# First stage of a graph layer: x loads and statistics ahead of the weight products and edge tables

## The chip, the cores and the metric

The kernel runs on one core of a Trainium2 chip. The metric is device time in microseconds, from the start to the end of one execution, as the median of several runs. The names of the engines are those of the profile: PE (TensorE matmul), PEld (its weight loads), DVE (VectorE), ACT (ScalarE), POOL (GpSimd) and SP (SyncE, which here only issues transfers). POOL's transfers go through a queue whose descriptors are written by software, SP's through one that hardware serves; both use the core's 16 DMA engines.

## What is computed

x has 50000 rows of 256 values, and there are 25000 edges (src, dst), sorted by dst, with two weights each. A row-wise layer norm and a relu come first; a batch norm over all 50000 rows follows, so its mean and variance need a whole pass over x before anything else can be finished. Then come one step of a gated graph network and a residual.

```python
h = jnp.maximum(_layernorm(x, axis=-1), 0.0)
mean = jnp.mean(h, axis=0); var = jnp.var(h, axis=0)
b = (h - mean) * rsqrt(var + EPS) * gamma + beta
a_in  = segment_sum((b @ W_in  + b_in )[src] * iw[:, None], dst, N)
a_out = segment_sum((b @ W_out + b_out)[dst] * ow[:, None], src, N)
xi = concatenate((a_in, a_out), axis=1) @ W_x2i + b_x2i
hh = b @ W_h2h
gate = sigmoid(xi[:, :256] + hh[:, :256]); new = tanh(xi[:, 256:] + hh[:, 256:])
out = x + new + gate * (b - new)
```

## The kernel before

The kernel has three stages, written as one program per engine with semaphores between them. All the order within an engine is the order of its program.

**First stage: statistics of x.** The rows of x lie in 98 groups, 97 of 128 x 4 rows (512 KB each) and a rest of 112 x 3. Four slots of xs and hs hold them. For each group SP loads it (load1), VectorE takes layer-norm statistics (L722, L730), ScalarE the square root (L519), VectorE factor and offset (L707, L714), ScalarE normalizes and applies the relu (L512, four passes), TensorE transposes (L991) and VectorE takes the column statistics of the transposed group (L700). ScalarE's square root of a group stands ahead of its passes over the group before; the columns lag by three groups. SP loads group g + 4 once `h_ready` says that group g is through the relu. When all 98 are done, VectorE waits for `hT_used` and aggregates the columns (bn_mv, L748), from which the batch norm's factor and offset come.

**What else lies there.** Ahead of its x loads SP waits for the edge buffers' memsets (`pads_set`) and issues 12 edge loads (L348 to L351). POOL zeroes a source tile, issues the first clears of `pre`, a table in HBM of 50,304 rows of 512 values (103 MB) to which stage two adds; it builds the identity, issues the weight loads and nine small ones, and then the rest of the clears in a loop (L434), at most two in flight. There are 96 clears of 1 MB and three rest clears (L437). TensorE's program begins with the transposes of the edge rows (L964), the transposes of the message weights (L970) and the products of the message weights with W_x2i (L977), 16 matmuls, that VectorE copies out as M (L692); only then come the group transposes. ScalarE waits for these products before its first group, as hs holds the message weights until then. VectorE does its constants and the edge tables (L677 to L685) ahead of its first group.

**Between the stages.** VectorE scales the weights by the batch norm (L766), ScalarE and VectorE split them in high and low parts, TensorE works out constant rows (L1009 to L1018), and `spare_used` releases the third stage's first x loads.

**Second stage: 196 tiles of 128 edges.** POOL gathers x rows for source and target (L444), seven tiles ahead; they are normalized, merged, multiplied by M, and POOL adds the sums to `pre` in HBM by scatters (L458). The first scatter waits for all clears. VectorE takes the statistics of tile t + 4's gathered rows (L803) while it works on tile t. **Third stage:** 98 groups again, with the gates.

## Time and profile before

| | us |
|---|---|
| median of 3 runs | 2520.37 (2517.18 to 2520.85) |
| the profiled execution | 2520.93 |
| its span | 2519.2 |
| first stage and hand-over, until the constants are set | about 444 |
| tile loop | about 444 to 1778 |
| third stage | about 1778 to the end |

Busy time over the whole span is 87% for PE, 85% for DVE, 61% for ACT and 72% for POOL, which are averages over three stages that look quite different. The page cuts the span in 40 slices of 63 us; the rate of the transfers in GB/s shows best where one stage ends and another begins. All positions below are microseconds from the start of the span.

### The profile page before, as it was taken

The numbers are of one execution on the slowest core, as the hardware profiler recorded it, in microseconds if no ns is written. First come the engines' busy times: TensorE is split into PE (matmuls) and PEld (weight loads), VectorE is DVE, ScalarE is ACT, GpSimd is POOL, SyncE is SP. The second block draws the span as 40 slices with busy tenths as digits, with TensorE's granted clock in tenths as the row PEclk, the third lists the DMA queues.
The fourth block names the chain that finished last, engine by engine and source line by source line (L and its number), as shares of the span: only waits on it lengthen the run. The fifth ranks groups of instructions, "written<-read, shape, count | busy, mean of one in ns | idle before, by whom it ended". The sixth has DMA issues, their size and how long they took to land.

```text
span 2519.2 us, 43529 instructions
## 1 busy us (share of the span) xinstructions
PE 2202.0 (87%) x10237; PEld 1675.7 (67%) x10237; DVE 2131.4 (85%) x7509; ACT 1548.2 (61%) x3058; POOL 1804.4 (72%) x1496
## 2 busy tenths in 40 slices
PE   3555555899999999999999999999999999999998
PEld 1444343666766676667667666767788888878886
DVE  3888887888888888888888888887799999999998
ACT  1666654566666666666666666666666666666665
POOL 3111111677777777777777777776899999999999
PEclk9555555999999999999999999999999999999999
DMA  8999994577777777777777777777778787787776
GB/s 333 397 397 400 397 399 183 121 116 117 116 119 116 118 118 115 117 118 117 117 116 117 118 116 118 118 115 104 222 280 286 274 284 278 277 285 273 282 282 222
DMA packets 147618, 516.21 MB, mean 205 GB/s; under 512 B 20844, under 2 KB 21624, under 8 KB 122616
## 3 DMA queue, kind: packets, MB, share of 16 engines
q0 software_dynamic: 90336, 259.32, 49.1%
q1 hardware_dynamic: 57240, 256.43, 28.5%
q8 instruction: 14, 0.23, 0.0%
q14 instruction: 28, 0.23, 0.0%
HBM read 258.68 MB, written 256.98 MB: 205 GB/s over the span
## 4 chain that ended last, share of the span: by engine, by line
DVE 25%; issue 21%; ACT 21%; POOL 20%; DMA 9%; PE 2%; DVEq 1%; ACTq 1%; SPq 1%; POOLq 0%
POOL hs L476 9%; POOL hs L481 9%; ACT g L584 8%; DMA xs<-in_x 8%; DVE e_stats L803 6%; DVE out_lo L790 4%; ACT gT_hi L596 4%; DVE gT_lo L781 4%; ACT in_hi L559 4%; DVE ln_stats L722 2%; DVE e_mv L811 2%; ACT hs L512 2%; ACT s_hi L591 2%; POOL g L487 2%; DVE moved L859 1%
## 5 line engine op out<-in xcount | busy, mean ns | idle before, releaser
L458 POOL DMA_INDIRECT pre_gates<-pres,rows_u x392 | 620.1, 1582 | 210.8 <-issue 139.3
L444 POOL DMA_INDIRECT pres<-in_x,gather_cols x392 | 385.4, 983 | 168.3 <-issue 62.7
L512 ACT ACTIVATE hs<-xs,ln_b,ln_r 128x256 f32<-128x256 f32 (+1 forms) x782 | 416.1, 592 | 69.3 <-DMA xs<-in_x 69.1
L991 PE MATMUL psum<-ident,hs 128*128 128x128 f32 (+1 forms) x782 | 191.3, 426 | 186.1 <-ACT hs L512 185.9
L1023 PE MATMUL psum<-M_hi,gT_hi 128*128 128x512 f32 x784 | 326.3, 416 | 0.0
L1023 PE MATMUL psum<-Wh_hi,gT_hi 128*128 128x512 f32 (+1 forms) x782 | 310.9, 398 | 0.0
L1025 PE MATMUL psum<-M_hi,gT_lo 128*128 128x512 f32 x784 | 310.7, 396 | 0.0
L1024 PE MATMUL psum<-Wh_lo,gT_hi 128*128 128x512 f32 (+1 forms) x782 | 309.0, 395 | 0.0
L1024 PE MATMUL psum<-M_lo,gT_hi 128*128 128x512 f32 x784 | 308.8, 394 | 0.0
L1025 PE MATMUL psum<-Wh_hi,gT_lo 128*128 128x512 f32 (+1 forms) x782 | 307.7, 393 | 0.0
L991 PEld LDWEIGHTS psum<-ident,hs 128*128 128x128 f32 (+1 forms) x782 | 153.1, 223 | 224.7 <-issue 157.9
L434 POOL DMA_DIRECT2D pre_gates<-pres x94 | 50.0, 532 | 323.6 <-DMA pre_gates<-pres 323.6
L781 DVE TENSOR_TENSOR gT_lo<-psum,gT_hi 128x512 fp32r<-128x512 f32 x196 | 135.5, 691 | 163.7 <-ACT gT_hi L596 163.7
L1034 PEld LDWEIGHTS psum<-merge,g 128*128 128x128 f32 x1568 | 236.7, 191 | 37.4 <-issue 1.3
L476 POOL TENSOR_TENSOR hs<-hs,A_rows 128x512 f32<-128x512 f32 x196 | 254.0, 1296 | 3.8 <-PE psum L1104 3.8
L481 POOL TENSOR_TENSOR hs<-hs,C_rows 128x512 f32<-128x512 f32 x196 | 253.3, 1292 | 0.3
L487 POOL TENSOR_TENSOR g<-hs,xs 128x512 f32<-128x512 f32 x196 | 252.2, 1287 | 1.1 <-DVE hs L933 1.1
L912 DVE TENSOR_TENSOR psum<-psum,pres 128x1024 f32<-128x1024 f32 x196 | 239.7, 1223 | 9.5 <-DMA pres<-pre_gates 8.5
L1034 PE MATMUL psum<-merge,g 128*128 128x128 f32 x1568 | 239.7, 275 | 0.0
L574 ACT COPY pres<-psum 128x512 f32<-128x512 f32 x196 | 115.0, 587 | 185.5 <-DVE out_lo L790 181.5
L584 ACT ACTIVATE g<-pres,e_b,e_r 128x256 f32<-128x256 f32 x392 | 214.3, 596 | 2.9 <-DVE e_b L820 2.9
L564 ACT COPY pres<-psum 128x512 f32<-128x512 f32 x196 | 115.0, 587 | 162.2 <-DVE in_lo L785 148.2
(148 smaller groups left out, 5376.5 us busy)
## 6 DMA issues: line engine op xcount, KB each, us to landing
pre_gates<-pres POOLq DMA_DIRECT2D x98, 1024.0 KB, 7.7
xs<-in_x SPq DMA_DIRECT2D x194, 512.0 KB, 5.0
pres<-pre_gates SPq DMA_DIRECT2D x97, 1024.0 KB, 6.9
out<-g SPq DMA_DIRECT2D x97, 512.0 KB, 4.8
pres<-in_x,gather_cols POOLq DMA_INDIRECT x392, 3.6
pre_gates<-pres,rows_u POOLq DMA_INDIRECT x392, 4.8
Wx<-in_L_gnn_W_x2i POOLq DMA_DIRECT2D x2, 512.0 KB, 8.5
xs<-in_x SPq DMA_DIRECT2D x2, 336.0 KB, 4.3
```

Source lines behind the costliest of these rows:

```text
L444: nc.gpsimd.indirect_dma_start(out=xg[d][t % SLOTS], out_offset=None, in_=x, in_offset=bass.IndirectOffsetOnAxis(ap=gather_cols[:, t, d:d ...
L458: nc.gpsimd.indirect_dma_start(out=pre, out_offset=bass.IndirectOffsetOnAxis(ap=rows_u[:, t % SLOTS, d:d + 1], axis=0), in_=pre_new[d][t % ...
L476: nc.gpsimd.tensor_tensor(h, h, A_rows[0:p.parts, 0:p.rows, :], ALU.mult).then_inc(bn_scaled, 1)
L481: nc.gpsimd.tensor_tensor(h, h, C_rows[0:p.parts, 0:p.rows, :], ALU.add).then_inc(bn_h_ready, 1)
L487: nc.gpsimd.tensor_tensor(results[p.slot % 2][0:p.parts, p.j0:p.j1, :], hs[0:p.parts, p.slot, p.j0:p.j1, :], xs[0:p.parts, p.slot, p.j0:p. ...
L512: ins = nc.scalar.activation(hs[0:n_p, b, j, :], xs[0:n_p, b, j, :], ACT.Relu, bias=ln_b[0:n_p, bass.ds(group, 1), j], scale=ln_r[0:n_p, b ...
L584: ins = nc.scalar.activation(g[:, b, d, :], xg[d][b], ACT.Relu, bias=e_b[:, b, d:d + 1], scale=e_r[:, b, d:d + 1])
L991: ins = transpose(hT_ps1[b][c][:, j * n_p:(j + 1) * n_p], hs[0:n_p, b, j, c * P:(c + 1) * P], ident[0:n_p, 0:n_p])
L1023: mm(to, left_hi, right_hi, start=first, stop=False)
L1024: mm(to, left_hi, right_lo, start=False, stop=False)
L1025: return mm(to, left_lo, right_hi, start=False, stop=last)
L1034: ins = mm(gT_ps[b % 2][:, d, c, :], g[:, b, d, c * P:(c + 1) * P], merge[:, b, d, :], start=True, stop=True)
```

## The change

The order of the first stage is rebuilt in every engine's program.

- SP's edge loads go to POOL's queue; its program now begins with the x loads.
- `CLEARS_AHEAD` is 3 instead of 2. The clears are issued in turns of three (each waits for the clear of the same place in the turn before): turns 0 and 1 around the weight loads, then the small loads and the 12 edge loads, then turns 2 to 25, each clear of which also waits until a certain group is through the relu (3 clears to 4 groups), then turns 26 to 28 without that wait. Then POOL waits for the edge tables and issues the gathers of 4 tiles; turns 29 to 31 and the rest clears follow, and after these the gathers of tiles 4 to 6 and the scatters.
- ScalarE no longer waits for the products.
- VectorE's first groups come directly after three memsets. Edge tables, copies of the transposed weights, the constants' memsets, and the copies of M stand behind the last columns, mixed with the batch norm's steps.
- TensorE's group transposes head its program; edge transposes, weight transposes and products follow behind `hT_used`.
- The message weights and their transposes leave hs for a part of the pres buffer that stage two fills later.

```diff
@@ -76,7 +76,7 @@
-    CLEARS_AHEAD = 2
+    CLEARS_AHEAD = 3
@@ -185,7 +182,9 @@
...
-        assert CLEAR * H2 <= GATHERED
+        assert CLEAR * H2 <= GATHERED and 2 * KC * D <= 2 * H2
+        Wmsg, WmsgT = [pres_flat[:, NEW + k * 2 * H2:NEW + k * 2 * H2 + 2 * KC * D].rearrange("p (d c n) -> p d c n", d=2, c=KC)
+                       for k in range(2)]
@@ -341,16 +340,6 @@
-            sp.wait_ge(pads_set, 2)
-            tail = TILES - 1 - P
-            for a, rows in ((dst, edge_rows_i[:, 0]), (src, edge_rows_i[:, 1]),
-                            (w_in_edge, edge_rows[:, 2]), (w_out_edge, edge_rows[:, 3])):
-                sp.dma_start(rows[:, 0, :], a[0:P * P].rearrange("(t e) -> t e", e=P)).then_inc(edges_in, 16)
-                sp.dma_start(rows[0:tail, 1, :],
-                             a[P * P:(TILES - 1) * P].rearrange("(t e) -> t e", e=P)).then_inc(edges_in, 16)
-                sp.dma_start(rows[tail:tail + 1, 1, 0:LAST_E],
-                             a[(TILES - 1) * P:E].rearrange("(t e) -> t e", t=1)).then_inc(edges_in, 16)
-
             def load1(group, turn, b):
@@ -422,20 +411,34 @@
             for d in range(2):
                 pool.dma_start(Wx[:, d], W_x2i[d * D:(d + 1) * D, :].rearrange("(c p) n -> p c n", p=P)).then_inc(weights_in, 16)
             pool.dma_start(Wh[:], W_h2h.rearrange("(c p) n -> p c n", p=P)).then_inc(weights_in, 16)
+            def clear(i, k):
+                pool.wait_ge(pre_cleared[k], i * 16)
+                pool.dma_start(pre_by_p[:, bass.ds((i * CLEARS_AHEAD + k) * (CLEAR * H2), CLEAR * H2)],
+                               zeros).then_inc(pre_cleared[k], 16)
+
+            for k in range(CLEARS_AHEAD):
+                clear(1, k)
             for a, where in ((gamma, gb[:, 0]), (beta, gb[:, 1]), (b_in, bmsg[:, IN]), (b_out, bmsg[:, OUT])):
                 for c in range(KC):
                     pool.dma_start(where[:, c:c + 1], a[c * P:(c + 1) * P].rearrange("(p o) -> p o", o=1)).then_inc(weights_in, 16)
             pool.dma_start(bx_row[:], b_x2i.rearrange("(o n) -> o n", o=1)).then_inc(weights_in, 16)
-
-
-            with pool.Fori(1, CLEARS // CLEARS_AHEAD) as i:
+            pool.wait_ge(pads_set, 2)
+            tail = TILES - 1 - P
+            for a, rows in ((dst, edge_rows_i[:, 0]), (src, edge_rows_i[:, 1]),
+                            (w_in_edge, edge_rows[:, 2]), (w_out_edge, edge_rows[:, 3])):
+                pool.dma_start(rows[:, 0, :], a[0:P * P].rearrange("(t e) -> t e", e=P)).then_inc(edges_in, 16)
+                pool.dma_start(rows[0:tail, 1, :],
+                             a[P * P:(TILES - 1) * P].rearrange("(t e) -> t e", e=P)).then_inc(edges_in, 16)
+                pool.dma_start(rows[tail:tail + 1, 1, 0:LAST_E],
+                             a[(TILES - 1) * P:E].rearrange("(t e) -> t e", t=1)).then_inc(edges_in, 16)
+
+            with pool.Fori(2, BODIES + 2) as i:
                 for k in range(CLEARS_AHEAD):
-                    pool.wait_ge(pre_cleared[k], i * 16)
-                    pool.dma_start(pre_by_p[:, bass.ds((i * CLEARS_AHEAD + k) * (CLEAR * H2), CLEAR * H2)],
-                                   zeros).then_inc(pre_cleared[k], 16)
-            for k, (r, n) in enumerate(REST_CLEARS):
-                pool.dma_start(pre_by_p[:, r * H2:(r + n) * H2], zeros[:, 0:n * H2]).then_inc(rest_cleared, 16)
-
+                    pool.wait_ge(h_ready, (i - 2) * SLOTS + k + 1)
+                    clear(i, k)
+            with pool.Fori(BODIES + 2, BODIES + 5) as i:
+                for k in range(CLEARS_AHEAD):
+                    clear(i, k)
 
             GATHERS_AHEAD = SLOTS + 3
 
@@ -460,7 +463,15 @@
                     in_=pre_new[d][t % SLOTS][:, :], in_offset=None, compute_op=ALU.add).then_inc(scattered[d], 16)
 
             pool.wait_ge(edge_tables, 1)
-            for t in range(GATHERS_AHEAD):
+            for t in range(SLOTS):
+                for d in range(2):
+                    gather(t, d)
+            with pool.Fori(BODIES + 5, CLEARS // CLEARS_AHEAD) as i:
+                for k in range(CLEARS_AHEAD):
+                    clear(i, k)
+            for k, (r, n) in enumerate(REST_CLEARS):
+                pool.dma_start(pre_by_p[:, r * H2:(r + n) * H2], zeros[:, 0:n * H2]).then_inc(rest_cleared, 16)
+            for t in range(SLOTS, GATHERS_AHEAD):
                 for d in range(2):
                     gather(t, d)
             for t in range(TILES):
@@ -504,7 +515,6 @@
         @block.scalar
         def _(act):
             act.wait_ge(pads_set, 1)
-            act.wait_ge(M_ready, 2 * KC)
             def relu_rows(group, b, j0, j1):
                 n_p, _ = size(group)
@@ -660,38 +670,6 @@
             v.memset(eps_col[:], EPS).then_inc(pads_set, 1)
             v.memset(edge_rows_i[:], PAD_ROW)
             v.memset(edge_rows[:, 2:4], 0.0).then_inc(pads_set, 1)
...
-            dve.wait_ge(edges_in, 12 * 16)
-            v.tensor_copy(edge_rows[:, 0:2], edge_rows_i[:]).then_inc(rows_ready, 1)
...
-            v.tensor_scalar(gather_cols[:, :, 1], edge_cols[:, :, 0], float(N - 1), None, ALU.min).then_inc(edge_tables, 1)
-                dve.wait_ge(WT_ready, d + 1)
-                v.tensor_copy(WmsgT[:, d], bank[2 + d][:, :].rearrange("p (c n) -> p c n", c=KC)).then_inc(WT_saved, 1)
-                    dve.wait_ge(M_ready, d * KC + c + 1)
-                    v.tensor_copy(M[:, d, c, :], bank[4 + d * KC + c][:, :]).then_inc(M_saved, 1)
             def columns(group, b):
@@ -739,14 +717,38 @@
             for group in range(GROUPS - 3, GROUPS):
                 columns(group, group % SLOTS)
             dve.wait_ge(hT_used, GROUPS)
-
-            def stage(t, b):
-                v.tensor_copy(cols[:, b, :], edge_cols[:, bass.ds(t, 1), :].rearrange("p a k -> p (a k)")).then_inc(cols_ready, 1)
-            stage(0, 0)
-
+            dve.wait_ge(edges_in, 12 * 16)
+            v.tensor_copy(edge_rows[:, 0:2], edge_rows_i[:]).then_inc(rows_ready, 1)
             for c in range(KC):
                 ins = v.bn_aggr(bn_mv[:, c, :], col_stats[:, c].rearrange("p g s -> p (g s)"))
             ins.then_inc(bn_var, 1)
+            for blk in range(2):
+                w = (P, TILES - P)[blk]
+                dve.wait_ge(edgeT_ready, blk + 1)
+                link(v.tensor_copy(edge_cols[:, blk * P:blk * P + w, :].rearrange("p t k -> p k t"),
+                                   bank[blk][:, :].rearrange("p (k t) -> p k t", k=4)[:, :, 0:w]))
+
+            v.tensor_scalar(gather_cols[:, :, 0], edge_cols[:, :, 1], float(N - 1), None, ALU.min)
+            v.tensor_scalar(gather_cols[:, :, 1], edge_cols[:, :, 0], float(N - 1), None, ALU.min).then_inc(edge_tables, 1)
+            for d in range(2):
+                dve.wait_ge(WT_ready, d + 1)
+                v.tensor_copy(WmsgT[:, d], bank[2 + d][:, :].rearrange("p (c n) -> p c n", c=KC)).then_inc(WT_saved, 1)
...
+            def stage(t, b):
+                v.tensor_copy(cols[:, b, :], edge_cols[:, bass.ds(t, 1), :].rearrange("p a k -> p (a k)")).then_inc(cols_ready, 1)
+
             dve.wait_ge(weights_in, 14 * 16)
             dve.wait_ge(bn_std_ready, 1)
             link(v.reciprocal(bn_rstd[:], bn_std[:]))
@@ -761,6 +763,12 @@
             ins.then_inc(bn_cols_ready, 1)
 
 
+            stage(0, 0)
+            for d in range(2):
+                for c in range(KC):
+                    dve.wait_ge(M_ready, d * KC + c + 1)
+                    v.tensor_copy(M[:, d, c, :], bank[4 + d * KC + c][:, :]).then_inc(M_saved, 1)
+            dve.wait_ge(M_saved, 2 * KC)
             for k, raw in enumerate(weights):
                 c = k // 3
                 v.tensor_scalar(scaled[k][:, 0:D], raw[:, 0:D], bn_A[:, c:c + 1], 0.5, ALU.mult, ALU.mult)
@@ -957,6 +965,17 @@
         def _(pe):
             mm, transpose = nc.tensor.matmul, nc.tensor.transpose
             pe.wait_ge(pool_const, 1)
+            def nodes1(group, turn, b):
+                n_p, n_r = size(group)
+                pe.wait_ge(h_ready, group + 1)
+                before(pe, hT_used, group, SLOTS)
+                for c in range(KC):
+                    for j in range(n_r):
+                        ins = transpose(hT_ps1[b][c][:, j * n_p:(j + 1) * n_p], hs[0:n_p, b, j, c * P:(c + 1) * P],
+                                        ident[0:n_p, 0:n_p])
+                ins.then_inc(hT_ready, 1)
+            over_groups(pe, nodes1)
+            pe.wait_ge(hT_used, GROUPS)
             pe.wait_ge(rows_ready, 1)
             for blk in range(2):
                 w = (P, TILES - P)[blk]
```

## Rows read from the trace of the kernel before

**Rows 1.** The page's slices of time: transfer rate in each fortieth of the span.

```profile
GB/s 333 397 397 400 397 399 183 121 116 117 116 119 116 118 118 115 117 118 117 117 116 117 118 116 118 118 115 104 222 280 286 274 284 278 277 285 273 282 282 222
```

**Rows 2.** Stretches: us; busy PE, PEld, DVE, ACT, POOL; PEclk; DMA share; GB/s.

```profile
0.00:60.00 60.00, 17.86 (x57) 10.98 (x57) 22.67 (x76) 10.48 (x22) 19.39 (x39) 0.93 0.88 328
...
60.00:380.00 320.00, 165.32 (x673) 132.03 (x674) 261.81 (x1011) 193.11 (x420) 42.34 (x80) 0.50 1.00 398
...
405.00:410.00 5.00, 2.11 (x9) 1.72 (x10) 3.46 (x13) 2.64 (x6) 0.00 (x0) 0.50 0.62 194
```

**Rows 3.** The chain of waits to 520 us: start, length, what.

```profile
by line: DMA xs<-in_x 36.8%; DVE ln_stats L722 10.3%; ACT hs L512 9.2%; issue 8.5%; DVE ln_mv L730 3.2%; DVE col_stats L700 2.4%; DMA edge_rows<-in_edge_weight_n 2.2%; PE psum L977 1.8%; SPq L351 1.7%; DVE e_stats L803 1.6%; ACT g L584 1.5%
...
33.06 9.27 PE psum L977 x16
...
68.28 7.88 DMA xs<-in_x
```

**Rows 4.** The waits from 60 to 380 us: total us, times, longest.

```profile
POOL pre_gates L434 <- DMA pre_gates<-pres: 281.3, 80, 5.0
...
DVE ln_stats L722 <- DMA xs<-in_x: 56.2, 49, 2.8
```

**Rows 5.** Groups by line, 60 to 380 us: busy us, mean ns, idle.

```profile
L512 ACT ACTIVATE hs<-xs,ln_b,ln_r 128x256 f32<-128x256 f32 x336 | 173.8, 588 | 0.0
...
L434 POOL DMA_DIRECT2D pre_gates<-pres x80 | 42.5, 531 | 281.3 <-DMA pre_gates<-pres 281.3
```

**Rows 6.** The timeline (start, length, engine), POOL's gathers and first scatter, VectorE's tile 4.

```profile
390.24 1.03 POOL L444 DMA_INDIRECT pres<-in_x,gather_cols  x1 [0.30 <-issue]
...
461.25 0.73 DVE L803 BATCH_NORM_STATS2 e_stats<-pres 128x6 f32<-128x256 f32 x2
...
462.34 1.65 POOL L458 DMA_INDIRECT pre_gates<-pres,rows_u  x1 [5.75 <-DVE rows_u L865]
```

**Rows 7.** The timeline of the start, POOL's and SP's queues.

```profile
9.39 1.11 POOL L427 DMA_DIRECT2D gb<-in_L_gnn_gamma  x2
...
14.17 1.11 POOL L434 DMA_DIRECT2D pre_gates<-pres  x2
...
23.41 3.25 SPq L358 DMA_DIRECT2D xs<-in_x  x4
```

**Rows 8.** The timeline of the loop over groups: VectorE and ScalarE.

```profile
208.48 1.39 DVE L722 BATCH_NORM_STATS2 ln_stats<-xs 128x6 f32<-128x256 f32 x4
...
211.62 1.39 DVE L722 BATCH_NORM_STATS2 ln_stats<-xs 128x6 f32<-128x256 f32 x4
...
371.82 1.41 DVE L722 BATCH_NORM_STATS2 ln_stats<-xs 128x6 f32<-128x256 f32 x4 [0.94 <-DMA xs<-in_x]
...
373.95 2.06 ACT L512 ACTIVATE hs<-xs,ln_b,ln_r 128x256 f32<-128x256 f32 x4
...
383.06 1.41 DVE L722 BATCH_NORM_STATS2 ln_stats<-xs 128x6 f32<-128x256 f32 x4 [0.68 <-DMA xs<-in_x]
```

**Rows 9.** The timeline of VectorE at the end of the first stage.

```profile
412.72 1.06 DVE L722 BATCH_NORM_STATS2 ln_stats<-xs 112x6 f32<-112x256 f32 x3
...
420.79 5.47 DVE L748 BATCH_NORM_AGGREGATE bn_mv<-col_stats 128x2 f32<-128x588 f32 x2
...
429.06 0.34 DVE L766 TENSOR_SCALAR xs<-M,bn_A 128x256 f32<-128x256 f32 x1
```

**Rows 10.** The timeline of edge tables and weight products.

```profile
28.34 0.43 DVE L677 CAST edge_rows<-edge_rows_i 128x512 f32<-128x512 int32 x1 [21.65 <-DMA edge_rows<-in_edge_weight_n]
...
30.04 1.76 DVE L681 COPY edge_cols<-psum 128x512 f32<-128x512 f32 x2 [1.27 <-PE psum L964]
...
34.93 0.34 PEld L977 LDWEIGHTS psum<-Wx,hs 128*128 128x128 f32 x1 [0.52 <-issue]
...
35.79 0.34 PEld L977 LDWEIGHTS psum<-Wx,hs 128*128 128x128 f32 x1 [0.52 <-issue]
...
42.36 0.69 DVE L692 COPY M<-psum 128x512 f32<-128x512 f32 x1 [1.03 <-PE psum L977]
```

More of the change, by code:

```diff
@@ L139, in build @@
         hs = sb("hs", [P, SLOTS, ROWS, D])
-        Wmsg = hs[:, 0].rearrange("p (d c) n -> p d c n", d=2)
-        WmsgT = hs[:, 1].rearrange("p (d c) n -> p d c n", d=2)
         spare = [xs[:, k // 2].rearrange("p r f -> p (r f)")[:, (k % 2) * H2:(k % 2 + 1) * H2] for k in range(2 * SLOTS)]
@@ L749, in _ @@
             ins.then_inc(bn_var, 1)
+            for blk in range(2):
[8 more added lines that the diff above has]
+                v.tensor_copy(WmsgT[:, d], bank[2 + d][:, :].rearrange("p (c n) -> p c n", c=KC)).then_inc(WT_saved, 1)
+            v.memset(const4[:].bitcast(F32), 0.0)
+            v.memset(s4[:].bitcast(F32), 0.0)
+            link(v.memset(pick2[:].bitcast(F32), 0.0))
+            v.memset(pick2[0:2, :].bitcast(F32), 1.0)
+            dve.wait_ge(pool_const, 1)
+            link(v.tensor_copy(dummy_rows[:], iota_i[:]))
+            link(v.tensor_scalar(row_masks[:, 0:1], dummy_rows[:, 0:1], 2.0, None, ALU.is_ge))
+            v.tensor_scalar(row_masks[:, 1:2], row_masks[:, 0:1], -1.0, None, ALU.mult)
+            link(v.scalar_tensor_tensor(row_masks[:, 2:3], row_masks[:, 0:1], -2.0, dummy_rows[:, 0:1], ALU.mult, ALU.add))
+            v.tensor_scalar(row_masks[:, 3:4], row_masks[:, 2:3], -2.0, 1.0, ALU.mult, ALU.add)
+            link(v.tensor_scalar(dummy_rows[:], dummy_rows[:], float(DUMMY), None, ALU.add))
+            def stage(t, b):
+                v.tensor_copy(cols[:, b, :], edge_cols[:, bass.ds(t, 1), :].rearrange("p a k -> p (a k)")).then_inc(cols_ready, 1)
             dve.wait_ge(weights_in, 14 * 16)
@@ L983, in _ @@
             pe.wait_ge(M_saved, 2 * KC)
-            def nodes1(group, turn, b):
-                n_p, n_r = size(group)
-                pe.wait_ge(h_ready, group + 1)
-                before(pe, hT_used, group, SLOTS)
-                for c in range(KC):
-                    for j in range(n_r):
-                        ins = transpose(hT_ps1[b][c][:, j * n_p:(j + 1) * n_p], hs[0:n_p, b, j, c * P:(c + 1) * P],
-                                        ident[0:n_p, 0:n_p])
-                ins.then_inc(hT_ready, 1)
-            over_groups(pe, nodes1)
             def spread_indices(t, b):
```

20 lines of the change are left out of this document (removed).

## The prediction

> **What bounds the kernel now.** I read the page first. Its slices of time show three stretches: about six slices at some 400 GB/s, then twenty at 115 to 120, then twelve at 270 to 290 [rows 1]. The change touches the first stretch and the hand-over to the second; nothing in the tile loop or in the third stage is edited, so the question is at what time the tile loop starts.
>
> The stretches of time come next [rows 2]. From 60 to 380 us the transfers move 398 GB/s with a busy share of 1.00, VectorE works 262 of 320 us, TensorE half the time at a granted clock of 0.50. No engine is full, the DMA is. From 0 to 60 us only 328 GB/s moved.
>
> The chain of waits says what that means for the end [rows 3]. Up to 520 us 37% of it is the landing of x. Before the first statistics, near 43 us, it runs through the edge loads (2.2%) and the weight products of TensorE (9.27 us at 33.06). In the loop, x landings such as the one of 7.88 us stand between a ScalarE pass and the next statistics.
>
> The waits agree [rows 4]: VectorE waits 56 us in that stretch for x, while POOL, which issues the clears of pre, waits 281 us for earlier clears, so clears are never short of work. The groups by line count what both streams got [rows 5]: 336 ScalarE passes, 4 to a group, are 84 groups; beside them 80 clears. A group of x is 128 x 4 x 256 x 4 bytes = 0.524 MB, a clear 1.049 MB: 44.0 + 83.9 = 127.9 MB in 320 us, 400 GB/s, and 3.81 us per group. The stage is long because two thirds of its bytes are clears, which nobody needs before the first scatter at 462 us [rows 6].
>
> **The change part by part.** The profiled execution took 2520.93 us (span 2519.2 and 1.7 around it), 0.6 above the median of 2520.37; the sum is made against 2520.9.
>
> *x first.* The four first x loads leave at about 2 us, not behind twelve edge loads at 23.41 [rows 7], and ScalarE no longer waits for the products. First statistics at about 8 us (my estimate: 2.1 MB of x and up to 3.1 MB of clears start at 3 to 5 us) rather than 43.
>
> *Clears held.* 3 clears to 4 groups instead of 80 to 84. Bytes per group fall to 0.524 + 0.75 x 1.049 = 1.311 MB, at 398 GB/s 3.29 us. Two other limits must lie below that. VectorE without a wait needs 211.62 - 208.48 = 3.14 us per group [rows 8]. The loop through the slots: statistics at 371.82, the ScalarE pass of the group before ends at 376.01, which releases a load whose statistics start at 383.06: 4.19 + 7.05 us for three groups, 3.75 each. At 3.29 the landing must come down from 7.05 to 5.7 us. It can, because a quarter of the releases have no clear beside them; but margins are thin, and I add 2 us over the stage.
>
> Now the end by bytes. Ahead of the last x landing: x 51.2, weights 2.1, edges 0.4, and the 6 + 72 clears, 81.8, together 135.5 MB, 340 us at 398. The first minute of before lost 60 x (1 - 328/398) = 10.6 us; I take 8, as x fills part of it. Last landing near 348. In before the last statistics start at 412.72, and bn_mv, which follows the last columns, at 420.8 [rows 9]: 8 us; the transfers stop near 408, as the stretch from 405 to 410 is busy 0.62 [rows 2]. So 11 to 12 us of tail: 359, with the 2 above 361. Call this t0, against 420.7: **60 us earlier**. By rate it is 8 + 98 x 3.29 + 8 = 338 for a perfect loop; the bytes rule, since the loop starts with 6 clears and the weights beside it.
>
> *Products and edge tables behind t0.* Edge casts, transposes, products of weights: in before 28.34 to 43.05 [rows 10], in front of everything; now after t0. Beside it runs bn_mv, 5.47 us [rows 9], which VectorE did there anyway. Order on VectorE after t0: cast 0.5, bn_mv to 5.9, edge columns 1.8, gather columns 0.5, transposed weights: the first product starts at t0 + 9.0. 16 matmuls take 9.27 us (the first are 0.86 us apart, the mean is 0.58), and the last copy ends 10.0 after the start: t0 + 19.0. The constants' memsets and the batch-norm columns (6 us) lie inside that wait, costing nothing; without it they would cost these 6. In before the scaling of the weights began at 429.06, t0 + 8.4 [rows 9]. So **10.6 us later**. Were all products at half clock, 16 x 0.86 is 4.5 more; if instead the small products behind them start on a risen clock, four or so at 0.43, 1.7 less. I keep 10.6. ScalarE and TensorE have nothing else queued then; the tile loop waits behind it.
>
> *Edge and small loads on POOL.* Twelve issues of 0.55 us (the smalls' price: 14.17 back to 9.39 is nine issues), 6.6 us in POOL's queue ahead of the held clears, and the second three clears wait there for the first. POOL enters its held loop near 29 us with some 4 groups passed, and catches up at one clear a group against 0.75. This costs nothing at t0; the edges are needed only there.
>
> *Clears behind the gathers.* After the held loop POOL issues 9 more, waits for the edge tables (t0 + 8.4), issues 8 gathers at about 1.3 us (1.03 and 0.30 of idle time, 10 us), then 9 clears and 3 rests, and only then gathers 4 to 6 and the scatters. In before the gathers began at 390.24, hidden behind x [rows 6]. The price: who waits is VectorE's statistics of tile 4's gathered rows, at 461.25. Shifted by 60 - 10.6 = 49.4 they are due at 411.9. By bytes the last clear can't land before (51.2 + 2.5 + 103.0 + 1.0 gathers + 2.1 of the third stage's first x) = 159.8 MB / 398 = 401.5, + 8 lost at the start = 409.5, and some 3 us for POOL's issues and gather 4 itself: 412.5 to 414. **A stall of 1 to 2 us**; between nothing and 10, if the transfers run dry while POOL issues gathers. Later scatters are free: POOL has three tiles of lead.
>
> Sum: -60 + 10.6 + 1.5 = -48, 2520.9 - 48 = 2473, and by the median **2472 us**.
>
> **A rule against it.** The rows show bytes split 44.0 to 83.9, one third to x, while both streams are always waiting [rows 4, 5]. The Trainium skill, DMA: Bandwidth & Descriptors, section Queues, rings and completion order, states that each DMA engine goes round the queues that have work, a whole packet of one before the next. The trace agrees with that: the share goes by turns, not by who is needed. By that rule x stays at a third as long as any clear is queued, and the stage keeps its 3.81 us, which is rival 1; the forecast needs the queue of clears to run empty.
>
> **The rivals.**
> 1. *The hold doesn't bite*: the clears behind POOL's late start never catch up, the split stays at one third, 3.81 us per group. t0 = 8 + 98 x 3.81 + 8 = 389, 31.5 earlier, less 10.6: 21 gained, 2500. For it: landings of 7 to 8 us in the chain [rows 3]. Against: one clear per group served, 0.75 asked for, so four clears of backlog are gone in about 16 groups.
> 2. *x runs away*: loads at VectorE's 3.14 us, t0 = 324, and clears lag. Then gather 4 becomes the bound: it can't land before about 410, and 461.25 - 410 = 51 is all that can be won: 2470. With a start that loses 4 us rather than 8 and 400 GB/s, 2463. This is why the forecast can't be much too slow.
> 3. *Slower*: x loads and clears are now released by the same event, so every x load meets a fresh clear, and three may be in flight for two. If a load has to sit behind one more clear (1.049 MB / 398 = 2.6 us), landing grows from 7.05 to 9.7 us, (4.19 + 9.7) / 3 = 4.63 us per group, t0 = 8 + 454 + 8 = 470; 49 + 10.6 = 60 lost, 2581. It decides from a period of 4.0 us (t0 of 410, which the products' 10.6 use up), a landing of 7.8 us. Against: it would leave the DMA idle, since only 3 clears per 4 groups can be asked for.
> 4. *Clears and gathers late*: POOL reaches the gathers some 10 to 15 us after the tables, tile -4 and tile 4 both wait: 2483 to 2490.
>
> **How the numbers follow.** Forecast with rival 2's floor, 2462 to 2482: 0.60. Rival 4: 0.12. Rival 1 and what lies between: 0.15. Below 2462: 0.06. Within 0.2% (5 us, about what a measurement of this kernel can tell from no change): 0.03. Slower, rival 3: 0.04. Faster 0.93. The range reaches from 2460 to 2497: it leaves out 0.05 below, the far half of rival 1, and the last two.
>
> **What would show it.** x loads at 2 us and first statistics near 8; ScalarE passes every 3.3 us in the middle, with 75 clears to 100 groups and transfers still near 400 GB/s; end of columns at 355 to 367; first product 9 us behind it, scaling 19; statistics of tile 4 at 410 to 416 with a short wait for a gather; tile loop and third stage unchanged. Wrong it would be with a period of 3.8, with transfers under 380 GB/s in the middle (a loop bound by landing, not by bytes), or with a wait of over 10 us for a gather.

## The result and the profile after

| | us |
|---|---|
| before, median of 4 runs | 2520.61 (2517.18 to 2528.21) |
| after, median of 4 runs | 2495.95 (2493.98 to 2501.21) |
| ratio after to before | 0.9909, 95% interval 0.9888 to 0.9931 |
| the profiled execution of after | 2497.72 (span 2495.8) |

The kernel is 24.7 us faster, half of the 48 that were forecast. The slices of the page answer to [rows 1]: the first of the early slices rose from 333 to 379 GB/s, and the five behind it, at 397 to 400 before, are now at 350 to 389.

```profile
GB/s 379 389 357 354 350 371 374 111 118 117 116 118 117 118 116 118 116 117 117 116 118 115 119 116 118 116 118 100 245 273 281 284 275 278 285 278 275 284 282 224
```

The stretch from 100 to 350 us answers to [rows 2] (us; busy PE, PEld, DVE, ACT, POOL; PEclk; DMA share; GB/s).

```profile
100.00:350.00 250.00, 134.17 (x547) 106.78 (x545) 211.78 (x818) 157.78 (x342) 27.09 (x51) 0.50 0.95 357
```

357 GB/s where before moved 398, and 5% of the DMA engines' time without a packet. The same stretch by waits and by line answers to [rows 4, 5].

```profile
POOL pre_gates L416 <- ACT hs L522: 221.6, 51, 8.0
...
DVE ln_stats L700 <- DMA xs<-in_x: 35.2, 31, 2.7
```

```profile
L522 ACT ACTIVATE hs<-xs,ln_b,ln_r 128x256 f32<-128x256 f32 x274 | 141.8, 587 | 0.0
...
L416 POOL DMA_DIRECT2D pre_gates<-pres x51 | 27.1, 531 | 221.6 <-ACT hs L522 221.6
```

So the hold does bite: POOL waits for the relu of a group, not for clears, and 51 clears go with 274 / 4 = 68.5 groups, 0.745 each. Yet the period is 250 / 68.5 = 3.65 us, not 3.29. The view by queue (q0 carries POOL's clears, q1 SP's x loads: packets, MB, time as a share of the 16 engines) says where it goes, first from 60 to 380 us of the kernel before:

```profile
q0 software_dynamic: 11479, 83.66, 63.3%
q1 hardware_dynamic: 12026, 43.75, 37.1%
```

and then from 100 to 350 us of the kernel after:

```profile
q0 software_dynamic: 7333, 53.42, 50.8%
q1 hardware_dynamic: 9818, 35.76, 43.9%
```

A megabyte of clears took 0.633 x 320 / 83.66 = 2.42 us of the 16 engines before and 2.38 after. A megabyte of x took 2.71 before and 0.439 x 250 / 35.76 = 3.07 after. Per group that is 1.60 us for x (1.42 before), 1.85 for the clears, and the 5% of idle DMA, 0.19: 3.65. This is an account of where the period lies. It does not say yet why x takes longer.

The median time in us from issue to landing of an x load is the last number of these lines, of the same two stretches before and after:

```profile
xs<-in_x SPq DMA_DIRECT2D x85, 512.0 KB, 6.7
...
xs<-in_x SPq DMA_DIRECT2D x68, 512.0 KB, 6.1
```

The timeline of after from its start to the first scatter (start, length, engine, line, what):

```profile
4.20 1.40 DVE L700 BATCH_NORM_STATS2 ln_stats<-xs 128x6 f32<-128x256 f32 x4 [2.02 <-DMA xs<-in_x]
...
367.59 1.06 DVE L700 BATCH_NORM_STATS2 ln_stats<-xs 112x6 f32<-112x256 f32 x3
...
373.43 2.12 DVE L678 BATCH_NORM_STATS2 col_stats<-psum 128x6 f32<-128x512 f32 x4 [1.35 <-PE psum L974]
...
384.24 9.92 PE L996 MATMUL psum<-Wx,pres 128*128 128x512 f32 x16 [4.84 <-DVE pres L735]
...
388.00 0.53 POOL L416 DMA_DIRECT2D pre_gates<-pres  x1 [1.88 <-DMA pre_gates<-pres]
388.94 1.05 POOL L447 DMA_INDIRECT pres<-in_x,gather_cols  x1 [0.41 <-issue]
...
394.92 0.35 DVE L774 TENSOR_SCALAR xs<-M,bn_A 128x256 f32<-128x256 f32 x1
...
420.41 0.53 POOL L416 DMA_DIRECT2D pre_gates<-pres  x1 [4.17 <-DMA pre_gates<-pres]
421.02 1.59 POOL L473 DMA_DIRECT2D pre_gates<-pres  x3
422.91 1.00 POOL L447 DMA_INDIRECT pres<-in_x,gather_cols  x1 [0.30 <-issue]
...
437.25 0.75 DVE L811 BATCH_NORM_STATS2 e_stats<-pres 128x6 f32<-128x256 f32 x2 [12.15 <-DMA pres<-in_x,gather_cols]
...
438.35 1.64 POOL L461 DMA_INDIRECT pre_gates<-pres,rows_u  x1 [8.15 <-DVE rows_u L873]
```

The first statistics come at 4.20, the last at 367.59, the columns end at 375.55 (t0), 45.1 us before the 420.7 of before. The scaling begins at t0 + 19.4, and the constants are done at 407.68, t0 + 32.1 against t0 + 23.2 before: 8.9 us given back. Then VectorE's statistics of tile 4 wait 12.15 us for a gather that POOL could issue only behind the last clears. In the chain of waits of after that gather is the longest landing there:

```profile
400.00 8.28 DMA pre_gates<-pres
...
408.93 10.84 DMA pre_gates<-pres
...
424.22 13.01 DMA pres<-in_x,gather_cols
```

-45.1 + 8.9 + 12.2 = -24.0; the first scatter is 462.34 - 438.35 = 24.0 earlier [rows 6], and from it to the end of the span both kernels take 2057 us.

### The profile page after: what moved, and what is told of

Read it like the earlier page. It is cut to its first block, busy times and chain, and to the rows that moved or that the text cites. A ratio compares the mean times of both kernels' runs of the same rounds, so it can differ in the third digit from the quotient of the medians.

```text
span 2495.8 us, 43595 instructions
## 1 busy us (share of the span) xinstructions
PE 2200.8 (88%) x10237; PEld 1676.6 (67%) x10237; DVE 2132.0 (85%) x7509; ACT 1548.6 (62%) x3058; POOL 1807.2 (72%) x1508
## 4 chain that ended last, share of the span: by engine, by line
DVE 24%; POOL 21%; issue 21%; ACT 20%; DMA 11%; DVEq 1%; ACTq 1%; PE 1%; POOLq 0%; SPq 0%
POOL hs L492 10%; POOL hs L487 9%; ACT g L594 8%; DMA xs<-in_x 8%; DVE e_stats L811 5%; DVE out_lo L798 4%; ACT gT_hi L606 4%; DVE gT_lo L789 4%; ACT in_hi L569 4%; DVE ln_stats L700 2%; DVE e_mv L819 2%; ACT s_hi L601 2%; POOL g L498 2%; DMA pre_gates<-pres,rows_u 2%; DMA pre_gates<-pres 2%
## 5 line engine op out<-in xcount | busy, mean ns | idle before, releaser
L487 POOL TENSOR_TENSOR hs<-hs,A_rows 128x512 f32<-128x512 f32 x196 | 274.8, 1402 | 5.0 <-PE psum L1112 5.0
L492 POOL TENSOR_TENSOR hs<-hs,C_rows 128x512 f32<-128x512 f32 x196 | 274.3, 1400 | 0.3
L498 POOL TENSOR_TENSOR g<-hs,xs 128x512 f32<-128x512 f32 x196 | 273.0, 1394 | 0.9 <-DVE hs L941 0.9
L584 ACT COPY pres<-psum 128x512 f32<-128x512 f32 x196 | 115.0, 587 | 185.3 <-DVE out_lo L798 181.3
L638 ACT CAST gT_hi<-psum 128x512 fp32r<-128x512 f32 x196 | 114.6, 585 | 163.6 <-PE psum L1112 162.9
```

The source lines that it names most:

```text
L487: nc.gpsimd.tensor_tensor(h, h, A_rows[0:p.parts, 0:p.rows, :], ALU.mult).then_inc(bn_scaled, 1)
L492: nc.gpsimd.tensor_tensor(h, h, C_rows[0:p.parts, 0:p.rows, :], ALU.add).then_inc(bn_h_ready, 1)
L498: nc.gpsimd.tensor_tensor(results[p.slot % 2][0:p.parts, p.j0:p.j1, :], hs[0:p.parts, p.slot, p.j0:p.j1, :], xs[0:p.parts, p.slot, p.j0:p. ...
```

## The experiments

The first two ask why the period fell so little. Theory A: the hold leaves the DMA idle; without it more would move. Theory B: x packets cost more DMA time than the mean of the old mix. The next three are about the 12 us. Theory C: POOL's order makes them (the expectation of the fourth run calls this A); theory D: only the bytes that are left over do. All but one (named below) were timed against the kernel before on the same chip, but on several chips, so the ratios compare better than the times; after has 0.9909 [0.9888, 0.9931].

**The hold taken away.**

```diff
-                    pool.wait_ge(h_ready, (i - 2) * SLOTS + k + 1)
```

> The clears of turns 2 to 25 no longer wait for the groups' relu; three in flight is their only limit. Theory A: the hold starves the DMA, since the x loop waits for landings (each x load is released together with a clear) while clears that could fill the gaps are not issued. Then transfers return from 357 to some 398 GB/s in the middle of the stage, a group takes 3.8 to 3.95 us while clears last, the columns end at 380 to 390 instead of 375.6, and the last 12 clears still stand between the gathers: tile 4's statistics near 440, time 2497 to 2505 us. Theory B: x loads simply cost more DMA time than clears, the DMA is full at 357 GB/s in this mix; then the rate stays at 355 to 365, a group takes 4.2 us or more, and the time is 2515 us or more.

2510.73 us, 0.998 [0.9966, 0.9994]. From 100 to 300 us, the stretches' row and the view by queue:

```profile
100.00:300.00 200.00, 97.42 (x398) 77.58 (x396) 155.57 (x595) 113.59 (x247) 28.88 (x55) 0.50 1.02 415
```

```profile
q0 software_dynamic: 7851, 57.22, 68.7%
q1 hardware_dynamic: 7098, 25.82, 32.8%
```

415 GB/s, more than with the hold or before, but only 197 passes, 4.06 us per group, and t0 at 392.3. What more moved was clears; x got 25.82 MB where after has 28.57 in the same stretch. By the ratios the hold is worth some 18 us. Both theories' times were missed (2497 to 2505, or 2515 and more). Part of A holds, as the DMA has no gaps without the hold. With a full queue of clears beside it a megabyte of x costs 0.328 x 200 / 25.82 = 2.54 us, so part of B holds too: x is dearer, 3.07, in the held mix.

**The held clears put behind the loop.**

```diff
-            with pool.Fori(2, BODIES + 2) as i:
...
+            pool.wait_ge(h_ready, GROUPS)
...
-            with pool.Fori(BODIES + 5, CLEARS // CLEARS_AHEAD) as i:
+            with pool.Fori(2, CLEARS // CLEARS_AHEAD) as i:
```

> The 72 held clears and the 9 after them are issued behind the gathers of tiles 0 to 3, so that x is loaded with no clear beside it. Theory A: landings fall to 4 to 5 us, VectorE sets the pace at 3.14 us per group, columns end near 325 to 332, DMA share near 0.5. Theory B: a group of x costs over 2 us of DMA time, share 0.65 or more, and the pace stays above 3.3 us. Behind it 90 clears take 2.45 us each, some 220 us, so the first scatter comes near 560 us and the whole is slower than before: 2580 to 2620 us.

2646.38 us in a single execution; 2580 to 2620 was expected, with the first scatter near 560, but that came at 587.

```profile
100.00:300.00 200.00, 127.16 (x519) 101.78 (x520) 197.21 (x777) 148.72 (x323) 0.00 (x0) 0.50 0.50 168
```

```profile
q1 hardware_dynamic: 9233, 33.62, 50.0%
```

This is VectorE's own pace, 258 relu passes or 3.10 us per group, with x landing in 3.2 us and never awaited. The DMA is busy half the time, and still a megabyte of x takes 0.5 x 200 / 33.62 = 2.97. The price of x as the records have it is therefore no fixed number: some 3 alone or held, 2.5 to 2.7 where clears are always queued.

The trace's records of single packets, from 100 to 300 us, show what the price is made of. The median packet of x, 4096 bytes, takes 159 ns in every one of these kernels. The mean is 165 ns without the hold, 200 in after and 194 without clears, because 2%, 11% and 13% of the packets take over 240 ns, some near 1 us. So a packet of x does not cost more work in the held mix; some packets last longer, and what they wait for the records do not say. At the median times, 159 ns and 309 for the 8192 bytes of a clear's packet, a group and its 0.75 clears would take 128 x (159 + 0.75 x 309) / 16 ns = 3.13 us of the 16 engines, about VectorE's own pace.

**Gathers of tiles 4 to 6 ahead of the last 12 clears.**

```diff
-            for t in range(SLOTS):
+            for t in range(GATHERS_AHEAD):
                 for d in range(2):
                     gather(t, d)
...
-            for t in range(SLOTS, GATHERS_AHEAD):
-                for d in range(2):
-                    gather(t, d)
```

> Gathers of tiles 4 to 6 stand ahead of the last 12 clears on POOL, not behind them. If the wait of 12 us at tile 4's statistics (437 us, due at 425) is made by POOL's order, these statistics come at 425 to 427; the late clears then begin near 420, the first scatter comes near 450 instead of 438 and the gathers behind it are 5 to 10 us late for tile 7: 2490 to 2495 us. If it is made by the bytes that have to be moved in any order, tile 4 stays at 435 or later and the time at 2496 to 2502 us.

2502.47 us, 0.9941 [0.9925, 0.9958].

```profile
422.38 0.73 DVE L808 BATCH_NORM_STATS2 e_stats<-pres 128x6 f32<-128x256 f32 x2
...
449.69 1.65 POOL L461 DMA_INDIRECT pre_gates<-pres,rows_u  x1 [11.82 <-DMA pre_gates<-pres]
```

Tile 4 no longer waits, and its statistics come 15 us earlier than in after: so POOL's order makes that wait, as C has it. But the late clears now start at 417, the first scatter waits for them, 11.3 us later than in after, and the kernel is not faster (its interval overlaps with that of after; the forecasts were 2490 to 2495 and 2496 to 2502). The stall has moved.

**The last 12 clears on SP**, behind its last x load and the relu of the last group.

```diff
...
+            for r, n in LATE_CLEARS:
+                sp.dma_start(pre_by_p[:, r * H2:(r + n) * H2], zeros[:, 0:n * H2]).then_inc(rest_cleared, 16)
```

> The last 12 clears go from POOL's queue to SP's, behind the x loads and without waits between them; POOL goes from the gathers of tiles 0 to 3 to those of tiles 4 to 6. Theory A (order on POOL's queue makes the wait): 21 clears from 366 us on take some 55 us, done near 425, the first scatter near 428, tile 4's statistics at 425 to 427, time 2484 to 2488 us. If the bytes make it, gathers 0 to 3 land later between two full queues and tile 4 stays at 435 or later: 2494 us or more.

2495.9 us, 0.9907 [0.9891, 0.9924]: no gain. SP's twelve leave at 371.88; POOL's nine clears still stand ahead of its gathers, and the last four slow down beside SP's from some 2.5 us each to between 4.7 and 6.0; the gathers start at 398.05, and VectorE waits 15.04 us for the first instead of 12.15 for the fifth.

**All 21 late clears on SP**, so that POOL goes from its last held clear to the gathers. SP's list has all clears from turn 26 on, and a second thing differs from the edit above: they no longer wait for the relu of the last group, so they leave at 365.82, straight behind the last x load, and not at 371.88.

> The hold stays; all 21 clears behind the held ones (turns 26 to 31 and the rest) go to SP's queue right behind the last x load, so that POOL goes from the held clears to the edge tables and the gathers with nothing between. Theory C (after the columns' end the late clears cost what they block, POOL's issue order and the gathers queued behind them): columns end at 375 as with the change, gathers from 384, no wait over 3 us for them, tile 4's statistics at 425 to 428, the first scatter at 430 to 435: 2484 to 2488 us. Theory D (the bytes left over at the columns' end set the first scatter, and the tile loop can't be ahead of it): the wait only moves once more, 2493 to 2498 us.

2487.19 us, 0.9879 [0.9844, 0.9914]. By the ratios that is some 8 us below after, with intervals that overlap; the rows show the change better.

```profile
387.19 1.05 POOL L456 DMA_INDIRECT pres<-in_x,gather_cols  x1 [17.53 <-DVE gather_cols L736]
...
430.68 1.65 POOL L470 DMA_INDIRECT pre_gates<-pres,rows_u  x1 [7.44 <-DMA pre_gates<-pres]
```

t0 is no better (378.9), and the statistics of tiles 0 to 4 wait for nothing. Only the first scatter waits for clears, and POOL has three tiles of lead there. So C and D each have a part: the order puts the wait in front of VectorE, and behind it stand bytes not yet written.

**Pieces of 4 KB.** A clear writes 8 KB per partition in one piece; here in two of 4 KB, in two halves of `pre`; the order is that of after.

```diff
+        pre_halves = pre_by_p[:, 0:CLEARS * CLEAR * H2].rearrange("p (h q) -> p h q", h=2)
+        HALF = CLEAR * H2 // 2
+        ZEROS = zeros.rearrange("p (h q) -> p h q", h=2)
...
+            return pre_halves[:, :, bass.ds(c * HALF, HALF)]
```

> The changed kernel with each clear written in pieces of 4 KB (two separate stretches per partition) rather than 8 KB, the size of the pieces of x; order, hold and bytes as they are. If the DMA engines take turns between the two queues piece by piece, x gets half of the bytes and not a third while both wait: landings fall from 6.5 to 5.5 us or less, a group takes 3.45 us or less instead of 3.65, columns end at 355 to 360 instead of 375.6. If the share goes by something else, 3.65 us and 375 stay. The clears behind it still bind the first tiles: 2488 to 2498 us in both cases.

2486.27 us, 0.9878 [0.9843, 0.9913].

```profile
100.00:300.00 200.00, 110.67 (x451) 88.47 (x452) 175.47 (x676) 130.14 (x282) 30.86 (x43) 0.50 0.99 374
```

```profile
q0 software_dynamic: 11712, 45.13, 55.5%
q1 hardware_dynamic: 8129, 29.63, 43.2%
```

3.54 us per group (226 passes), x at 2.92 us per megabyte, the DMA idle 1% instead of 5%, and t0 near 362.5, where the prediction had 361. Tile 4 still waits, 13.75 us. The stage is faster, but not by the turns that were expected: these asked for 3.45 us or less and a landing of 5.5, and the median landing stays at 6.1.

**Both: 4 KB pieces, and all late clears on SP.**

> Both edits: 4 KB pieces and the 21 late clears on SP, with the hold. By turns and theory C: columns end near 358, tile 4's statistics near 408, the first scatter near 425, which the four slots of the tile loop cover: 2466 to 2474 us. By theory D, the first scatter and with it the time are those of the bytes: 2484 us or more.

**2469.14 us** (2468.17 to 2470.59), 0.9811 [0.9777, 0.9846], the best of all.

```profile
361.24 5.47 DVE L729 BATCH_NORM_AGGREGATE bn_mv<-col_stats 128x2 f32<-128x588 f32 x2
...
369.20 1.06 POOL L458 DMA_INDIRECT pres<-in_x,gather_cols  x1 [16.75 <-DVE gather_cols L738]
...
410.51 0.73 DVE L817 BATCH_NORM_STATS2 e_stats<-pres 128x6 f32<-128x256 f32 x2
...
415.25 1.64 POOL L472 DMA_INDIRECT pre_gates<-pres,rows_u  x1 [9.41 <-DMA pre_gates<-pres]
```

The two together give more than their sum, by the ratios some 25 us below after against 8 and 8 alone, and the first scatter is 23.1 us earlier than in after against 7.7 and 11.4, as either alone leaves the other's wait standing. t0 (360.9), tile 4 (410.5) and the time are those of the prediction, but that is partly luck: the period is 3.52 us (227 passes) and not 3.29, and a start that lost less than the 8 us allowed for makes up for a part of it.

**4 KB pieces without the hold**, late clears on SP. If the queues took turns piece by piece, pieces of x and of clears of one size would share the DMA by halves, and no hold would be needed.

> As the one before, but without the hold: clears of turns 2 to 25 are issued as fast as three in flight allow. By turns x still gets half, a group takes 3.1 to 3.3 us (VectorE's own pace), transfers stay over 400 GB/s, columns end at 330 to 345, clears are done near 400, tile 4's statistics at 385 to 395: 2445 to 2458 us. If the share doesn't go by the size of a piece, a group takes 4.06 us as without the hold before, the columns end near 392 and the time is 2495 us or more.

2482.06 us, 0.9857 [0.9822, 0.9893], 24 to 37 us above what turns piece by piece would give; the other forecast, 2495 or more, was missed too. The period is 4.04 us (198 passes), as without the hold before.

```profile
q0 software_dynamic: 14117, 54.42, 68.3%
q1 hardware_dynamic: 7168, 26.12, 33.7%
```

x has 26.12 of 80.54 MB, 32%, as it had 31% of the bytes with 8 KB pieces. In packets of the profile, each one piece, it was 7098 against 7851 with 8 KB pieces and is 7168 against 14117 here: twice as many of clears as of x, so the queues do not take turns piece by piece. In whole transfers it stays near one to one: 49 loads to 55 clears there, 50 to 52 here, 85 to 80 in the kernel before from 60 to 380 us.

**The two 4 KB pieces side by side**, the rest as in the best kernel: was it the size or the two regions of memory?

```diff
-            return pre_halves[:, :, bass.ds(c * HALF, HALF)]
+            return pre_by_p[:, bass.ds(c * 2 * HALF, 2 * HALF)].rearrange("p (h q) -> p h q", h=2)
...
-        ZEROS = zeros.rearrange("p (h q) -> p h q", h=2)
+        ZEROS = zeros[:, 0:HALF].rearrange("p (o q) -> p o q", o=1).to_broadcast([P, 2, HALF])
```

> Like the run that had both 4 KB pieces and all late clears on SP, but the two 4 KB pieces of a clear lie side by side in DRAM (and both come from the same zeros), not in two halves of pre. If the size of a piece is what sped up the stage: 3.54 us per group in the middle, t0 near 361, about 2469 us. If it was that a clear went to two regions of DRAM: 3.65 us per group, t0 near 376 to 379, 2484 to 2488 us.

2471.52 us, 0.9806 [0.9787, 0.9824], 225 passes: it is not the two regions.

**Three clears to five groups**, in the best kernel; 36 clears are left for SP.

```diff
-                    pool.wait_ge(h_ready, (i - 2) * SLOTS + k + 1)
...
+                    pool.wait_ge(h_ready, (i - 2) * 5 + k + 1)
```

> Like the run with both 4 KB pieces and all late clears on SP (2469.1), but 3 clears to 5 groups where that has 3 to 4, and 36 clears on SP behind the last x load where that has 21. If the bytes beside x set the pace: 0.524 + 0.6 x 1.049 = 1.154 MB per group at 375 GB/s is 3.08, so VectorE's own 3.14 to 3.3 binds, t0 345 to 350, first scatter 425 to 430 with a wait for the last clears of 3 to 8 us, 2456 to 2462. If the bytes ahead of the first scatter bind (159.8 MB at 398 GB/s is 401.5, plus what the start loses), the gain is given back at the gathers and the first scatter: 2468 or more.

2497.53 us, 0.9911 [0.9892, 0.9929].

```profile
100.00:300.00 200.00, 111.29 (x454) 88.68 (x454) 176.13 (x678) 131.50 (x285) 23.68 (x33) 0.50 0.88 328
```

```profile
DVE ln_stats L706 <- DMA xs<-in_x: 21.2, 26, 1.8
```

The period does not fall, 3.51 (228 passes). A fifth of the clears beside x is gone, the DMA idles 12%, and VectorE waits for x as long as with 3 to 4. So bytes per group are not the bound here. And the clears left over cost nearly their full price, 28 us of time: the first scatter waits 44.31 us for them, to 446.74. Two more runs ask whether the bunching is it: three clears behind three groups in a row, then none for two.

**The same share, spread evenly**: with every group one clear of 5 KB per partition, late clears on SP.

```diff
+                pool.wait_ge(h_ready, g + k + 1)
...
+                pool.dma_start(pre_by_p[:, bass.ds((g + k) * SMALL + 6 * CLEAR * H2, SMALL)],
+                               zeros[:, 0:SMALL]).then_inc(small_cleared[k], 16)
```

> All late clears on SP. The held clears keep their bytes beside x at nearly 3 to 5 (0.625 MB for a group of 0.524 MB of x against 0.6 clears of 1.049 MB), but they come evenly: one clear of 5 KB a partition with every group, not three clears with three groups and then two groups with none. If the bunching of the clears is what kept 3 to 5 at 3.51 us per group with the DMA busy 0.88: the DMA time is 1.55 + 0.655 x 2.46 = 3.16, VectorE's own pace 3.10, so 3.15 to 3.3 per group, VectorE's wait for x under 12 us in 100 to 300 us, t0 325 to 335; then 30 clears' bytes more are left for SP and the first scatter binds at 415 to 430, 2468 to 2480 us. If the landing of x behind any clear sets the pace: 3.5 again, t0 near 358, 2495 us.

2477.44 us, 0.9829 [0.9803, 0.9855].

```profile
100.00:300.00 200.00, 118.93 (x485) 95.14 (x486) 186.45 (x729) 138.87 (x301) 32.25 (x61) 1.00 0.97 355
```

```profile
DVE ln_stats L717 <- DMA xs<-in_x: 10.6, 14, 1.9
```

```profile
427.19 1.64 POOL L483 DMA_INDIRECT pre_gates<-pres,rows_u  x1 [37.94 <-DMA pre_gates<-pres]
```

3.33 us per group (240 passes) with half the wait for x, and t0 at 345.6. That is a little slower than expected (t0 at 325 to 335), but it speaks for the bunching: with 2% more bytes per group than three to five the period fell by 0.18. (The piece differs too, 5 KB for two of 4; by the price of x, 3.15 us per megabyte against 2.90, that works the other way. And this profile had TensorE at the granted clock 1.00 in the stretch, that of three to five at 0.50; what that is worth stands in the last section.) What was won there is then awaited at the first scatter, 38 us.

**Evenly at three to four**: `SMALL` of 6 KB, the bytes of after.

> All late clears on SP, the same bytes beside x as in the kernel after (3 to 4), one clear of 6 KB a partition with every group, in one piece. If the bunching costs the 0.19 us per group that the DMA stood idle: 3.46 to 3.50, which is the DMA time of the two queues, DMA busy 0.99, t0 near 358, 2466 to 2470 us. If the 4 KB piece is what helped: 3.65 as with 8 KB pieces, DMA busy 0.95, t0 near 378, 2484 to 2488 us.

2480.92 us, 0.9841 [0.9821, 0.986]; the period is 3.64 (220 passes).

```profile
q0 software_dynamic: 7909, 43.19, 51.8%
q1 hardware_dynamic: 7906, 28.79, 45.4%
```

Expected was 3.46 to 3.50 if bunching alone made the idle time. The DMA idles less, 3%, but a megabyte of x costs 3.15 us: 1.65 per group, and the two queues together take 0.972 x 3.64 = 3.54. At this share the 4 KB pieces help (3.54, x at 2.92) and even spacing does not. Still t0 is 370.6, 8 us ahead of the 8 KB pieces with the same late clears. It was won at both ends of the loop, 80 relu passes against 77 from 20 to 100 us and 67 against 64 from 300 to 360.

## Why the prediction was off, step by step

- **x first: right.** First statistics at 4.20 (forecast 8, before 43), 38.8 us earlier.
- **The period: the step that failed.** "1.311 MB, at 398 GB/s 3.29 us" took the rate of a stretch in which a clear was always queued, and gave it to one in which the clears are held. There x costs 1.60 us of DMA time per group instead of 1.42, and 0.19 us stand idle: 357 GB/s, 3.65 us. The prediction named a rate under 380 as the sign of a loop bound by landing, not by bytes, and its working needed a landing of 5.7 us instead of 7.05 and said that it could come down so far. The median from issue to landing fell by 0.6 us only, from 6.7 to 6.1. That speaks for the loop through the slots: 7.05 - 0.6 makes it (4.19 + 6.45) / 3 = 3.55. The runs bear it out as a direction, not as a formula: without clears x lands in 3.2 us and VectorE sets the pace, without the hold in 7.7 with 4.06 per group, even at 5 KB in 5.1 with 3.33, but three to five has 5.3 with 3.51. So clears beside x hold up its landing, bunched ones more so in the runs at three to five; how much of it is queueing and how much the packets that last longer stays open.
- **The limits: too close to be taken one by one.** The prediction compared three limits as if only one of them could count, though they lay close together: 3.29 by bytes, 3.14 for VectorE (3.10 in the run without clears), 3.75 for the loop through the slots. VectorE waits for some groups and not for others (31 waits for x in 68 groups): its 3.10 and its wait of 35.2 / 68.5 = 0.51 make 3.61 of the 3.65. The margin of 2 us for that should have been near 17: t0 was 375.55 and not 361.
- **The tail to t0: right.** 8.0 us from the last statistics to the end of the columns, as read from [rows 9].
- **Products and tables behind t0: right, a little high.** First product at t0 + 8.7 (forecast 9.0), scaling at t0 + 19.4 (19.0), and 8.9 us given back at the constants against 10.6.
- **POOL's late start: right.** It catches up: in the middle it waits for groups, not for clears, at 0.745 clears per group.
- **Gather 4: mis-sized, 12.2 us for 1.5.** The working knew that this gather waits for all bytes, and put the last clear at 409.5 by bytes at 398 GB/s and 8 us of loss. From 100 to 350 us the transfers moved 41 GB/s less than that: 10.25 MB, 26 us at 398. These same bytes were in the main missed twice: 14.6 us in t0, and 10.7 more in the stall, 25 together. That the two sums agree so closely is partly luck. The start lost some 3 us (378 GB/s up to 60 us) where 8 were allowed for, and while POOL issued its gathers the transfers ran partly dry, as the upper bound of 10 had foreseen:

```profile
380.00:400.00 20.00, 14.93 (x29) 5.20 (x30) 17.92 (x51) 4.50 (x10) 10.76 (x14) 0.83 0.85 323
```

That is some 4 us of bytes at 398 GB/s. The bound was too low all the same, as it did not ask what the transfers had lost by then. That the clears ahead of the gathers hold POOL back shows in the row at 388.94, 5.3 us after the tables at 383.6.

- **The rule weighed against the change.** The prediction read the split of one third to two thirds as turns, as the Trainium skill, DMA: Bandwidth & Descriptors, section Queues, rings and completion order, has it: a whole packet of one queue, then of the next, a packet being typically some 9 to 17 descriptors. The runs without the hold do not speak against that. In the profile's count, which has each piece by itself, a load of x is some 144 records, 9 for each of the 16 engines; a clear is as many in 8 KB pieces and some 272, or 17, in 4 KB pieces. Turns of one load's part and one clear's part give x a third of the bytes with either piece, and the shares were 34, 31 and 32%. What the run with 4 KB pieces and no hold excludes is turns of single pieces, on which its forecast rested. That whole parts take turns is not shown: at most three clears and four loads could be in flight, and such limits can keep loads and clears near one to one as well. The loop through the slots, (4.19 + 7.5) / 3 = 3.9 us, comes near the 4.04 measured there, but takes the landing as given, and that depends on the share that x gets.
- **The rivals.** The time lies just inside the range, at the end kept for rival 1. Rival 1's time, 2500, was nearly met, but not by its mechanism: the hold bites. Of rival 4's mechanism half is there, on top of a late t0: POOL reached the gathers 5.3 us after the tables, not 10 to 15, and of the first tiles only tile 4 waited. Rival 2's mechanism, bytes as the floor, is what the faster kernels meet: in the best one, in both even ones and in the one with all late clears on SP the first scatter waits for the last clears. Rival 3's landing of 9.7 us did not come, 6.1 was the median.
- By its own steps: -45.1 for -60, +8.9 for +10.6, +12.2 for +1.5.

## What to carry to other kernels

A transfer rate belongs to a mix: when a change thins out one of two streams, look at how long its loads take to land and how far the landings scatter, and where several limits lie within a few tenths expect a period above the highest of them. A stream that is held back is not gone, and the same missing bytes come back at the next point that needs all of them; so look there before counting the gain, and put the remainder on a queue behind which nobody waits. Holding back more than the stage can use (three to five instead of three to four) put the first scatter off by 31 us for 2 us of t0.

## What the runs showed of the hardware

- The DMA time of a megabyte of x depends on what runs beside it: 2.54 us beside a full queue of clears (415 GB/s together), 2.97 alone, 2.96 to 3.15 beside held clears in pieces of 5 to 8 KB, 2.88 to 2.92 beside held ones of 4 KB. That of clears stayed between 2.37 and 2.51.
- The median packet of 4096, 5120, 6144 and 8192 bytes took 159, 196, 234 and 309 ns in these streams. Sixteen engines with 8192 bytes in 309 ns would move 424 GB/s, by this estimate; 415 was the most that a stretch of 200 us showed.
- Two 4 KB pieces in one clear cost POOL more to issue, 718 ns instead of 531, and still made the stage faster: t0 is 361 to 365 in the three runs with 4 KB pieces at three to four, and 373 to 379 in the four kernels with 8 KB pieces and the same hold. Why was not settled.
- The best kernel and its twin with adjacent pieces differ in TensorE's granted clock in the first stage, 0.50 (1.2 GHz) and 1.00 (2.4 GHz) from 100 to 300 us, and the higher clock gained nothing: 3.52 and 3.56 us per group, t0 at 360.9 and 364.6. Of the twin's four executions two had a mean clock of 0.92 and two of 0.995, and their times mix, 2470.67 and 2472.37 against 2470.18 and 2474.63.
